# The joints between four stages on 8 cores: a norm taken up one stage earlier, a mix moved into the scan's end, and blocks ended without GpSimd's drain

## The edit

- The scan's norm: `feed-forward 1` takes the statistics of the first half between its residual adds, scales, transposes and copies that half, and takes the statistics of the second half. The scan begins with the first half's products; it scales the second half at its start, and TensorE and ScalarE transpose and copy it later in the start-up, through the bank that C uses.
- The second half's mix is finished in the scan, block d waiting for its own skip, and both pairs of tiles are added to x there. The first half's statistics and roots for feed-forward 2 are taken in the scan as well.
- In the last 16 steps VectorE multiplies member 2 of each eight and the very last step; GpSimd multiplies the others. The last sum over states waits for each of its four steps by itself.
- All blocks end without GpSimd's drain. One `xnT` buffer serves all stages.

```diff
-    def __init__(self, st, exponent, xn=None):
+    def __init__(self, st, exponent):
...
-        self.xn = st.sb("xn", [P, TT, D]) if xn is None else xn
...
-        block = ctx.enter_context(nc.Block())
+        block = ctx.enter_context(nc.Block(no_gpsimd_drain=True))
...
-def residual_ffn(nc, const, name, branchT, branch_w, last_out=None, stored=None, x_out=None, begun=0, begun_sum=None):
+def residual_ffn(nc, const, name, branchT, branch_w, xnT, last_out=None, stored=None, x_out=None, mixed_sum=None, norm=None,
+                 ahead=None):
...
-        norm = Norm(st, const.exponent)
+        norm = Norm(st, const.exponent) if norm is None else norm
+        norm.xn = st.sb("xn", [P, TT, D])
         x = const.x
-        xnT = st.sb("xnT", [P, CB, T])
+        if ahead is not None:
+            ahead.xn = norm.xn
+            ahead_copied = st.sem("ahead_copied")
...
-        ps = [begun_sum if i == 1 and begun else st.ps(f"p{i}", [P, PAIR]) for i in range(4)]
-        halves = range(1 if begun else 0, 2)
+        ps = [mixed_sum if i == 1 and mixed_sum is not None else st.ps(f"p{i}", [P, PAIR]) for i in range(4)]
+        to_mix, to_norm = (range(2), range(2)) if mixed_sum is None else ((), range(1, 2))
...
         @block.gpsimd
         def _(pool):
-            for h in range(2):
+            for h in to_norm:
                 norm.roots(nc, pool, h)
             for n in range(len(POOL_MAKES)):
                 make_unit(nc.gpsimd, pool, POOL_MAKES, n)
+            if ahead is not None:
+                ahead.roots(nc, pool, 0)
 
         @block.vector
         def _(dve):
@@ -821,14 +826,13 @@
                     dve.wait_ge(recips_ready, t + 1)
                     nc.vector.tensor_tensor(branchT[late, KB - 1, HALF + t * P:HALF + (t + 1) * P], psX[1][late, cols],
                                             recips[late, cols], ALU.mult).then_inc(divided, 1)
-            for h in range(2):
-                if h in halves:
-                    done = 2 * (h - halves[0])
+            for h in to_norm:
+                if h in to_mix:
                     for n in range(2):
-                        dve.wait_ge(mixed, done + n + 1)
+                        dve.wait_ge(mixed, 2 * h + n + 1)
                         tiles = x[:, h * HT + 2 * n:h * HT + 2 * n + 2, :]
                         nc.vector.tensor_tensor(tiles, tiles, two_tiles(ps[h], n), ALU.add).then_inc(added, 1)
-                    dve.wait_ge(added, done + 2)
+                    dve.wait_ge(added, 2 * h + 2)
                 norm.statistics(nc, dve, h, x)
             for h in range(2):
                 norm.scale(nc, dve, h, x)
...
                 dve.wait_ge(out_ready, n + 1)
                 tiles = x[:, 2 * n:2 * n + 2, :]
                 nc.vector.tensor_tensor(tiles, tiles, two_tiles(psOut[n // 2], n % 2), ALU.add).then_inc(x_ready, 1)
+                if ahead is not None and n == 1:
+                    dve.wait_ge(x_ready, 2)
+                    ahead.statistics(nc, dve, 0, x)
             dve.wait_ge(x_ready, 4)
+            if ahead is not None:
+                ahead.scale(nc, dve, 0, x)
+                ahead.statistics(nc, dve, 1, x)
 
         @block.scalar
         def _(act):
@@ -877,6 +887,12 @@
                     act.wait_ge(piled, PILE.index(j - RELUS) + 1)
                 nc.scalar.activation(hidden[j % RELUS][:, :], s[:, :], ACT.Relu, bias=const.b1[:, j:j + 1],
                                      scale=const.w1[:, j:j + 1]).then_inc(relu_ready, 1)
+            if ahead is not None:
+                for c in range(CB):
+                    act.wait_ge(ahead.transposed, c + 1)
+                    nc.scalar.activation(xnT[:, c, 0:HALF], psX[1][:, c * HALF:(c + 1) * HALF], ACT.Copy)\
+                        .then_inc(ahead_copied, 1)
+                act.wait_ge(ahead_copied, CB)
...
-            for h in halves:
+            for h in to_mix:
                 for t in range(HT):
                     if last_out is not None and h == 1:
                         pe.wait_ge(divided, t + 1)
-                    for c in range(begun, KB):
+                    for c in range(KB):
                         mm = nc.tensor.matmul(ps[h][:, t * D:(t + 1) * D],
                                               branchT[:, c, (h * HT + t) * P:(h * HT + t + 1) * P], branch_w[:, c, :],
-                                              start=c == 0, stop=c == KB - 1 and (not begun or t % 2 == 1))
+                                              start=c == 0, stop=c == KB - 1)
                     if t % 2 == 1:
                         mm.then_inc(mixed, 1)
             for n in range(2):
-                if n in halves:
-                    pe.wait_ge(added, 2 * (n - halves[0] + 1))
+                if n in to_mix:
+                    pe.wait_ge(added, 2 * (n + 1))
                 for t in range(HT):
 
                     nc.tensor.matmul(psOut[n][:, t * D:(t + 1) * D], const.ones[:, :], const.bout[:, :],
@@ -932,9 +948,11 @@
                                           const.wout[n][:, :], start=False, stop=t % 2 == 1)
                     if t % 2 == 1:
                         mm.then_inc(out_ready, 1)
-
-
-def selective_scan(nc, const, y, dt_rows, c_rows, psW):
+            if ahead is not None:
+                ahead.transpose(nc, pe, 0, const.ident, psX[1])
+
+
+def selective_scan(nc, const, y, dt_rows, c_rows, psW, next_norm, xnT, norm):
...
-    on_dve = lambda n: member_of(n) in DVE_WEIGHS
+    on_dve = lambda n: member_of(n) in DVE_WEIGHS[:1 if n >= STEPS - 2 * GU else None] or n == STEPS - 1
...
-        norm = Norm(st, const.exponent, inT[:, 0, 0:2, :, :, :].rearrange("p a g s c -> p (a g s c)").rearrange("p (t c) -> p t c", c=D))
+        norm.xn = h[:, NH - 4:NH, :].rearrange("p n (u c) -> p (n u) c", c=D)
...
-        b_bank = lambda half: (bank(psI, 0) if half == 0 else bank(psW, 1))[:, 0:HT * NS]
+        b_bank = lambda half: (psC[:, :] if half == 0 else bank(psW, 1))[:, 0:HT * NS]
...
         def _(pool):
-            for half in range(2):
-                norm.roots(nc, pool, half)
+            norm.roots(nc, pool, 1)
...
-            pool.wait_ge(norm.transposed, 2 * CB)
...
+            next_norm.roots(nc, pool, 0)
 
         @block.vector
         def _(dve):
-            for half in range(2):
-                norm.statistics(nc, dve, half, const.x)
-            for half in range(2):
-                norm.scale(nc, dve, half, const.x)
+            norm.scale(nc, dve, 1, const.x)
...
-            dve.wait_ge(norm.transposed, 2 * CB)
-            nc.vector.tensor_copy(xnT[:, CB - 1, HALF:T], bank(psI, 1)).then_inc(xnT_last, 1)
+            def add_mixed(pair):
+
+                tiles = const.x[:, 2 * pair:2 * pair + 2, :]
+                dve.wait_ge(mixed, pair + 1)
+                nc.vector.tensor_tensor(tiles, tiles, bank(psW, pair % 2).rearrange("p (t c) -> p t c", c=D), ALU.add)\
+                    .then_inc(added, 1)
...
-                        tiles = const.x[:, 2 * pair:2 * pair + 2, :]
-                        dve.wait_ge(mixed, pair + 1)
-                        nc.vector.tensor_tensor(tiles, tiles, bank(psW, pair).rearrange("p (t c) -> p t c", c=D), ALU.add)\
-                            .then_inc(added, 1)
+                        add_mixed(pair)
             if on_dve(STEPS - 1):
                 weigh(STEPS - 1)
             for j in range(JOBS - 2, JOBS):
                 skip(j)
             dve.wait_ge(skipped, JOBS)
+            dve.wait_ge(added, 2)
+            next_norm.statistics(nc, dve, 0, const.x)
+            for pair in range(2, 4):
+                add_mixed(pair)
+            dve.wait_ge(added, 4)
 
         @block.scalar
         def _(act):
             nc.scalar.preload_act_table_set("natural_log_exp_and_others")
 
-            def turned_back(half, b):
-                act.wait_ge(norm.transposed, CB * half + b + 1)
-                nc.scalar.activation(xnT[:, b, half * HALF:(half + 1) * HALF], bank(psI if half else psW, b), ACT.Copy)\
-                    .then_inc(xnT_ready, 1)
+            def turned_back(b):
+                act.wait_ge(norm.transposed, CB + b + 1)
+                nc.scalar.activation(xnT[:, b, HALF:T], psC[:, :], ACT.Copy).then_inc(xnT_ready, 1)
...
-            for b in range(CB):
-                turned_back(0, b)
-            turned_back(1, 0)
...
             decay(ND - 1)
+            for b in range(CB):
+                turned_back(b)
             keep_turned(1)
...
-            norm.transpose(nc, pe, 0, const.ident, psW)
-            norm.transpose(nc, pe, 1, const.ident, psI)
-
             def normed(half):
-                if half == 0:
+                if half == 1:
                     pe.wait_ge(xnT_ready, CB)
+
+            def turn_xn(b):
+
+                if b == 0:
+                    pe.wait_ge(bc_staged, 2)
+                    pe.wait_ge(norm.xn_ready, 2 * HT)
                 else:
-                    pe.wait_ge(xnT_ready, 2 * CB - 1)
```

(61 more changed lines are left out.)

## What the kernel has to compute

```python
x = x + attention(layernorm(x), wq, wk_a, wk_b, wv_a, wv_b, wo)      # 16 heads of 16
x = x + ffn(layernorm(x), ...)
x = x + scan_branch(layernorm(x), ...)
x = x + ffn(layernorm(x), ...)

def scan_branch(x):                       # d_inner 512, d_state 16
    xc = silu(causal_conv4(x @ x_proj_w.T) + conv_b)
    B, C = x @ B_proj_w.T, x @ C_proj_w.T
    delta = softplus(x @ dt_proj_w.T + dt_proj_b)
    h[t] = exp(delta[t] * A) * h[t-1] + delta[t] * B[t] * xc[t]
    y[t] = sum_over_states(h[t] * C[t]) + D * xc[t]
    return y @ out_proj_w.T

def ffn(x):                               # 64 units, inner width 16
    s = x @ Win + bin_
    g = sum_h(relu(s * W1[:, h] + b1[:, h]) * W2[:, h]) + b2
    return g @ Wout + bout
```

## Baseline

| | |
|---|---|
| time, median of 3 runs | 550.86 us (549.25 to 551.81) |
| the profiled execution's own time | 548.19 us |
| span of its slowest core | 546.4 us |
| spans of the 8 cores | 541.7 to 546.4 us |
| busy: PE, DVE, ACT, POOL | 80%, 81%, 68%, 44% |
| feed-forward 1, first to last VectorE work | about 245 to 279.6 us |
| scan | about 280.1 to 513.0 us |
| feed-forward 2 | about 513.5 us to the end |

### Its profile

How to read it: one execution, slowest core, us unless ns; L and a number is a source line. 1 busy time by engine, 2 the same in 40 slices (tenths; PEclk the granted TensorE clock), 3 DMA queues, 4 the chain that set the end, 5 groups by cost and what they waited for, 6 DMA issues and landing times. The chain is left out here.

```text
span 546.4 us, 7135 instructions; the slowest of 8 cores (541.7 to 546.4 us)
## 1 busy us (share of the span) xinstructions
PE 439.6 (80%) x2294; PEld 182.5 (33%) x2308; DVE 441.6 (81%) x529; ACT 372.9 (68%) x746; POOL 238.9 (44%) x232
## 2 busy tenths in 40 slices
PE   1924888999999999989859778786787879787686
PEld 1500222222222222217343334443343335443343
DVE  4558988888898886138775879899999999999576
ACT  1410076778778878960717899999999998886052
POOL 3050100001210300001410588798898999998341
PEclk9985699999999999999989998798978989999799
DMA  8558285311303001000000853421340340000002
GB/s 180 145 164 216 104 174 119 78 48 36 77 5 81 12 12 21 19 4 0 0 1 22 144 127 78 96 81 29 74 91 20 78 96 1 1 2 1 0 0 77
DMA packets 31465, 34.33 MB, mean 63 GB/s; under 512 B 8196, under 2 KB 21749, under 8 KB 31429
## 3 DMA queue, kind: packets, MB, share of 16 engines
q1 hardware_dynamic: 31429, 33.89, 26.2%
HBM read 23.96 MB, written 7.50 MB: 58 GB/s over the span
## 5 line engine op out<-in xcount | busy, mean ns | idle before, releaser
L519 DVE TENSOR_REDUCE attn_maxima<-attn_p 128x1 f32<-128x1024 f32 x128 | 149.9, 1218 | 25.9 <-PE attn_p L686 24.0
L605 ACT ACTIVATE attn_probs<-attn_p 128x512 f32<-128x512 f32 x256 | 132.3, 623 | 31.5 <-PE attn_p L698 17.3
L1134 POOL TENSOR_TENSOR scan_hc<-scan_h,scan_cq 128x512 f32<-128x512 f32 x96 | 121.5, 1286 | 18.5 <-DVE scan_h L1208 12.0
L1544 PE MATMUL scan_in<-const_ident,scan_inT 128*128 128x128 f32 x512 | 86.3, 298 | 38.0 <-DVE scan_h L1208 31.3
L1375 ACT ACTIVATE scan_decay<-scan_dtq,const_a 128x512 f32<-128x512 f32 x120 | 85.9, 716 | 11.6 <-DVE scan_h L1208 10.8
L1544 PEld LDWEIGHTS scan_in<-const_ident,scan_inT 128*128 128x128 f32 x512 | 59.7, 150 | 99.2 <-DVE scan_h L1208 65.4
L1208 DVE TENSOR_TENSOR_SCAN scan_h<-scan_decay,scan_carry,scan_in 128x512 f32<-128x512 f32 x64 | 77.9, 1266 | 0.0
L1208 DVE TENSOR_TENSOR_SCAN scan_h<-scan_decay,scan_in 128x512 f32<-128x512 f32 x64 | 75.4, 1207 | 2.0 <-PE scan_in L1544 2.0
L684 PE MATMUL attn_p<-attn_k,attn_q_lo 64*128 64x512 bf16 x128 | 53.1, 416 | 22.5 <-DMA attn_k<-qk_parts 12.2
L712 PE MATMUL attn_p<-attn_probs,attn_v 128*32 128x512 f32 x512 | 68.2, 604 | 0.9 <-ACT attn_probs L605 0.8
L1126 POOL TENSOR_TENSOR scan_inT<-scan_dtxT,scan_bT 128x1024 f32<-128x1024 f32 (+1 forms) x38 | 61.2, 1613 | 15.5 <-ACT scan_bT L1342 14.1
(11 more groups left out here) (191 smaller groups left out, 590.3 us busy)
## 6 DMA issues: line engine op xcount, KB each, us to landing
scan_dtq<-dt_rows SPq DMA_DIRECT2D x32, 256.0 KB, 5.2
qk_parts<-attn_parts SPq DMA_DIRECT2D x16, 256.0 KB
attn_q_lo<-qk_parts SPq DMA_DIRECT2D x24, 128.0 KB, 3.3
attn_q_hi<-qk_parts SPq DMA_DIRECT2D x24, 128.0 KB, 4.2
attn_k<-qk_parts SPq DMA_DIRECT2D x24, 128.0 KB, 6.0
dt_rows<-scan_dt SPq DMA_DIRECT2D x8, 256.0 KB, 2.4
scan_cq<-c_rows SPq DMA_DIRECT2D x8, 192.0 KB, 6.9
const_x<-x SPq DMA_DIRECT2D x2, 512.0 KB, 6.4
```

The source lines that it names most:

```text
L519: nc.vector.tensor_reduce(maxima[i][:, c:c + 1], psM[m % 2][:, :], AX.X, ALU.max, negate=True)\
L605: nc.scalar.activation(probs[s % 2][:, h, :], psT[BANK[GH * s + h]], ACT.Exp, scale=SCALE)\
L1134: nc.gpsimd.tensor_tensor(hc[n % NHC][:, :], h[:, n % NH, :], cq[:, quad_of(n), span_of(chunk_of(n))], ALU.mult).then_inc(pool_weighed, 1)
L1544: tr = nc.tensor.transpose(bank(psI, n % NI)[:, t * P:(t + 1) * P], inT[:, m % 2, t, member, :, :].rearrange("p s c -> p (s c)"), const.id ...
```

## Forecast, written ahead of the run

At each joint one engine after another holds the path while the others idle. Gains of 2.5 + 5 + 0.2 = 7.7 us off 550.9 give 543.2 us, range 540.3 to 547.2.

## On the chip

Faster: a run takes 1.2% less time than it did.

| | before | changed |
|---|---|---|
| time, median | 551.34 us (549.25 to 552.55, 4 runs) | 544.41 us (543.97 to 545.03, 4 runs) |
| ratio to before | 1 | 0.9879, 95% interval 0.9846 to 0.9912 |
| span of the slowest core of the profiled execution | 546.4 us | 542.4 us |
| busy: PE, DVE, ACT, POOL | 80%, 81%, 68%, 44% | 81%, 81%, 69%, 44% |

The kernel is faster by 1.2%. The forecast of 543.2 us (540.3 to 547.2) held. In a few executions one die ran at a lower granted clock and took 2% or more longer; the ratios leave these out, and without them the medians of the three experiments with such executions are 542.80 instead of 542.85, 549.52 instead of 549.69 and 544.72 instead of 545.11 us.

The account below looks back on a forecast made before the run.

Parts of the forecast that it names:

- two VectorE products less in the last sixteen steps, 0.67 us each: Scan's end: two VectorE products go, 0.67 us each, and the last one comes back from GpSimd (1.27 us).
- sums by unit: Scan's end: summing over states unit by unit hides three quarters of the last sum; last skip near 509.8, not 513.01.
- the mix ahead of the meeting takes 5 us off the path: Scan into feed-forward 2: the 5.45 us mix starts before the engines meet, first-half statistics hide beside it; 5 us gained.
- against it stands the clock, which keeps this joint near 4 us: Scan into feed-forward 2: the mix may still meet a slow TensorE, keeping the last joint's gain nearer 4 us.
- the norm ahead gains 2.5 us at the scan's start: Feed-forward 1 into scan: first-half norm between residual adds starts the first product near 284.9, not 287.46; 2.5 us gained.
- ScalarE's two copies in the start-up cost nothing: Scan's start-up: second half's copies, 1.2 us, move behind the decays where ScalarE idles 2.09 us; nothing counted.
- the drain, 0.2 us at most: Attention into feed-forward 1: leaving out the drain gains 0.2 us at most.
- a worse phase of the 128 steps: Scan body: other engine phases at entry lose 0.08 us per step, 10 us, about 553 us; chance of slower 0.02.

## Looking back

### Why the forecast held, and which of its steps did not

The change made the kernel 1.2% faster (551.34 to 544.41 us, ratio 0.9879, interval 0.9846 to 0.9912). The forecast was 543.2 us from 2.5 us at the joint of feed-forward 1 and the scan, 5 us at the joint of the scan and feed-forward 2, and at most 0.2 us for the drain. A joint is the place where one stage ends and the next begins. The total came out right partly by luck: the first joint brought 0.33 us, and the second 5.33 us, in good part for other reasons than the forecast gave.

**Main cause.** The gain sits at the scan's end, and its largest piece is TensorE's clock. Before, TensorE stood idle for 3.8 us waiting for GpSimd's last product, and then ran the last sum over states, and the mix (the product with the output weights) for more than half of its time, at the lower of its two clocks (granted 0.50, 1.2 GHz, until 517.1 us): 1.93 and 5.45 us. In the changed kernel the granted clock is 1.00 (2.4 GHz) through the whole joint, and the mix takes 3.72 us. With four matmuls of no use put into the old kernel's idle time and nothing else changed, the sum took 1.06 us and the mix 3.69, the stretch from the last recurrence to feed-forward 2's hidden input s shrank from 18.66 to 16.04 us, and the kernel took 548.51 us (ratio 0.9968, interval 0.9945 to 0.9991). The whole change brings that stretch to 14.98 us. So of 3.68 us 2.62 are clock. What keeps the clock in the changed kernel is its order of the last products with C and of the last sum: with these two put back TensorE's idle time was 3.80 us again, the sum took 1.94 us and the stretch 17.01. With the changed kernel's mix and its adds put back into feed-forward 2 the stretch is 15.50, which leaves 0.54 us for the last product on VectorE (with the sum in units) and 0.52 us for the moved mix.

By the Trainium skill (TensorE: Matmul & The Clock Gate, Part 1) the array's slow state is its default and activity releases the full rate. The traces agree: the same 16 matmuls take 5.45 us behind idle time and 3.69 to 3.72 us behind work.

**Step: two VectorE products less in the last sixteen steps, 0.67 us each.** It held, a little smaller. From the start of recurrence 112 to the end of the last one (128) it took 22.41 us before and 21.21 after, within 0.01 us on all 8 cores; with the share of VectorE in these products and the last sum put back in the changed kernel it was 22.41 again. So 1.20 us are these products. From the fourth to the last recurrence it took 198.00 us before and 196.35 after. The other 0.45 us lie ahead of recurrence 112, where the cores of one run differ by 2.1 us before and 2.4 after, so they aren't shown to come from the change.

**Step: sums by unit (the last sum waits for each of its four steps by itself) hide three quarters of the last sum.** It failed. With the last sum put back to one wait, the last skip ended 2.74 us behind the last recurrence instead of 2.67. Eight matmuls in a row into four column groups take 1.06 us, and the last unit's two alone take about as long with their start (from the end of VectorE's product at 509.23 us to the end of the sum at 510.40), so next to nothing was hidden. What the unit sums do is keep TensorE at work: without them the clock fell during the sum or the mix on six of eight cores, the mix took 4.86 to 5.41 us instead of 3.72, and the path was 1.7 us longer. The forecast had the last skip, by this and the step before, 3.2 us earlier, and it came 1.65 + 1.48 = 3.13 us earlier, by luck. Of the 1.48 us behind the last recurrence 0.87 us are the sum's clock (4.15 to 3.28 us with TensorE kept busy in the old kernel), 0.54 us VectorE's product of 0.69 us in place of GpSimd's of 1.27 (to 2.74), and 0.07 us the unit sums.

**Step: the mix ahead of the meeting takes 5 us off the path.** The size of the joint was about right (1.65 us in the scan's body and 3.68 behind it), the reason was not. The forecast took the 5.45 us of the mix as fixed and hid them beside statistics and skip. With the mix, its adds and the first half's statistics put back into feed-forward 2 and the rest changed, the stretch grew by only 0.52 us, because the mix had shrunk to 3.69 us without being moved, and because the move made a wait longer: TensorE's bias products (3.70 us for 16 matmuls, 515.39 to 519.09) now start with the block and hold the norm's transposes, which wait 1.41 us behind the first scaled tile instead of 0.41, and from the second half's statistics to s it takes 8.09 us instead of 7.76. With the mix back in feed-forward 2 these are 0.41 and 7.77 us again.

**Step: against it stands the clock, which keeps this joint near 4 us.** It named the right thing with the wrong sign: I took the slow mix as given and didn't ask what the unit sums do to the idle time ahead of it. The profile of the kernel before shows 3.8 us of TensorE idle time ahead of the last sum; it was there to be read.

**Step: the norm ahead gains 2.5 us at the scan's start.** The mechanism was right on the timeline and mis-sized in the sum. From feed-forward 1's first output add to the scan's first product it takes 8.41 us instead of 11.10, 2.69 us less. But the product itself then takes 3.75 us in the median core instead of 1.96, and the delta product behind it is partly slow too, so to the first recurrence only 0.33 us are left (25.64 to 25.31). With the norm put back into the scan it was 25.69: 0.4 us for this whole part. Before, 16 transposes ran directly ahead of the product, and on four of eight cores it ran at the full clock (1.88 us; 2.04 to 3.12 on the others, where the clock came back during it). Now 8 transposes stand between idle times of 2.83 us and 1.45 to 1.63 us, and the granted clock is 0.50 when the product starts (3.39 to 3.75 us). With useless matmuls filling these two gaps the product was at full rate, the stretch took 22.85 us on every core, 2.46 us less, and the kernel took 542.85 us (ratio 0.9834, interval 0.979 to 0.9879, against 0.9879, interval 0.9846 to 0.9912, without them). The times alone have overlapping intervals; the stretch, which differs by 2.46 us and has no overlap between cores, decides.

**Step: ScalarE's two copies in the start-up cost nothing.** It held as far as the traces show. They stand at 306.96 and 308.56 us, behind the first recurrence (304.08 us) and in the idle time ahead of the next copy. From the first to the fourth recurrence it took 8.45 us against 8.59 before, and from the fourth to the sixteenth 24.37 against 24.54; no run isolated them.

**Step: the drain, 0.2 us at most.** It held: 1.74 us before, 1.67 after, at the one joint where GpSimd works last. At the other two joints the wait of the first engine to start was 0.52 and 0.54 us before and 0.49 and 0.62 after.

**The way in which it could have ended slower**, a worse phase of the 128 steps, did not come: 198.00 to 196.35 us.

In sum the stretches give 0.07 + 0.33 + 0.14 (first to fourth recurrence) + 1.65 + 3.68 = 5.9 us; the medians of whole runs differ by 6.9 us, with an interval of the ratio that runs from 4.9 to 8.5 us. The forecast's 7.7 us was 2.2 us too much at the scan's start, and right within half a microsecond at its end by a sum of partly wrong parts: too little for the clock, too much for the moved mix and the unit sums.

### What to carry to other kernels

At a joint, price every matmul at the clock that it will find there, not at the duration that it had: ask of each move whether it opens or closes an idle time of TensorE just ahead of work on the path. A test with matmuls of no use in the gap tells order and clock apart in one run. Work that is hidden only counts if it was still as long once the gap ahead of it is gone.

### What was not expected of the hardware

- Behind an idle time of 2.67 us the clock fell on six of eight cores, on four of them only in the mix, after 1.06 us of matmuls at full rate (granted clock 0.50, 5.41 us instead of 3.72), on two already in the sum; on two cores it stayed. So the same program has joints of 15.0 or 16.7 us, by core.
- The joints without a fall of the clock are alike to 0.04 us over eight cores (22.85 to 22.89 us at the scan's start, 16.03 to 16.04 at its end); where it falls, the cores spread by 1.6 and 1.5 us (24.20 to 25.80, 18.42 to 19.88). Spread over cores in a joint was here the sign of the clock.
- A sum of four units in four groups of 32 columns, eight matmuls, takes 1.06 us at full clock, while the two of one unit alone take 1.02 us and a single one 0.59: the groups overlap, and splitting them by unit shortens next to nothing.
